# Decoder layer with experts: unchanged results made late, rows of every expert resident, weights four deep, scatter behind the next deviation

## The chip, the cores and the metric

One core of a Trainium2 chip runs the whole kernel. The metric is device time in microseconds (us), the median of several runs. The engines are named as the profile names them: PE (TensorE), DVE (VectorE), ACT (ScalarE), POOL (GpSimd), SP (SyncE, which here only issues DMAs).

## What is computed

Eight sequences of 256 tokens with 128 features pass a post-norm decoder layer in float32: self attention with relative positions (16 heads of 8), cross attention over 1601 context rows, and a layer of 8 experts of which each token takes one. Each part is added to its input and normalized:

```python
x = _layernorm(x + attn(x))            # 16 heads, relative positions
x = _layernorm(x + xattn(x, ctx))      # 1601 context rows per sequence
# experts: idx = argmax(softmax(t @ Wr)); pos = rank of the token among those of its expert
kept = pos < cap                       # cap = 1.25 * 8 * 256 / 8 = 320
h = relu(einsum('ecd,edf->ecf', ein, W1))
eout = einsum('ecf,efd->ecd', h, W2)
comb = where(kept, eout[flat], t); factor = where(kept, pmax, 1)
x = _layernorm(x + comb * factor)
```

A token that is not kept leaves as the normalization of twice itself, which needs no expert: the kernel calls this the unchanged result. It writes it for every token and later overwrites the rows of the kept ones.

## The kernel before

The kernel is written by engine: five instruction streams, each in its own order, tied by semaphores. A plan (`at(j, name, b, arg)`, lines 61 to 133) puts every job into a slot `j`; all engines go through the slots in the same order, each doing its part of a job. A slot is no time: an engine runs ahead as far as its semaphores let it. A batch (one of 8 sequences) has 52 slots: 4 quads of 4 heads times 13 context tiles; `STEPS` is 416.

In each slot PE computes two score blocks for the row maxima (`unit`, line 1037, 22 slots ahead of use, reduced by DVE at line 849), the scores proper (`scores`, line 1058, exponentiated by ACT at line 715) and the product with the values (`attend`, line 1073). Between them stand the jobs of the next batch's self attention (`wp`, `norm1`, `x1T` and others) and of the last batch's end. The maxima run 22 slots ahead, so in the last 22 slots DVE has none to reduce.

The end of batch `b` lies at slots `f0 + 2` to `f0 + 16` with `f0 = 52 (b + 1)`: output projection and second normalization (`xo`, `norm2`, into `xall`), router (`rl`, `choose`), places (`cum`, `place`), dispatch (`disp`, line 656: two indirect DMAs by POOL put the token rows with factor and number into `d_disp` in DRAM). Then the unchanged result: `stat3` (DVE, line 967: moments of two tiles of `xall`), `dev3` (POOL, line 653: a power, behind `disp` in POOL's order), `norm3` (DVE, line 969: two `tensor_scalar` into `y2`) and `prestore` (SP, line 553: a DMA to `out`). DVE goes on to the next maxima only after `norm3`.

The experts follow the last slot. Their buffers lie in `ks_raw`, the keys of the cross attention, at most three quads of it (`later`, line 259). `wload` (line 556) loads the weights of experts 0 and 1 once the first quad of the last batch is done. SP (lines 570 to 583) waits until all tokens are dispatched, loads the rows of 4 experts (three DMAs each, `load_rows`), and then, for each later expert, waits for the product that frees a weight buffer, loads weights, waits for the landed scatter that frees a row buffer, and loads rows. PE (line 1234 on) transposes rows, makes the first product (8 matmuls), the next expert's transposes, and the second product (24). ACT and DVE take relu; DVE adds the rows (`added`, line 993), takes moments, and normalizes in `result` (line 1005) once POOL has the deviation. POOL (lines 672 to 685) has, per expert, in this order: deviation, wait for the normalized result, three indirect DMAs (scatters, line 679) into `out`.

Of the kernel before, what the change touches and what calls it, by code (L numbers as in the profile page):

```python
# [5 lines left out]
def decoder_layer(nc, x, ctx_in, w_self, pos_emb, w_cross, w_router, w1, w2, out):  # L6
# [6 lines left out]
    P = 128  # L13
# [51 lines left out]
    for b in range(B):  # L65
# [80 lines left out]
    with ctx:  # L146
# [121 lines left out]

        w1s = later(2, FF)
        w2s = later(2, FT * D).rearrange("p i (f d) -> p i f d", f=FT)  # L270
# [5 lines left out]
        res = later(2, NR, D)  # L276
        st4 = later(NR, 6)
        mv4 = later(2, NR, 2)
        rs4 = later(2, NR)
        st3 = sb("st3", [P, ST, 6])  # L280
        mv3 = sb("mv3", [P, ST, 2])
        rs3 = sb("rs3", [P, ST])

# [60 lines left out]
        s_sct = sem("tokens_dispatched")  # L344
        s_ew = [sem("expert_weights_loaded_0"), sem("expert_weights_loaded_1")]
        s_ei = [sem(f"expert_rows_loaded_{i}") for i in range(NE)]
        s_et = sem("expert_rows_transposed")
# [10 lines left out]
        s_pre = sem("unchanged_results_stored")  # L358
        s_es = [sem(f"expert_results_stored_{i}") for i in range(2)]

# [67 lines left out]
        def _(sp):  # L428
# [42 lines left out]
            def load_rows(e):  # L471
                for r in range(NR):
                    n = min(P, CAP - r * P)
                    sp.dma_start(ein[0:n, e % NE, r, :], d_disp[e * CAP + r * P:e * CAP + r * P + n, :]
                                 ).then_inc(s_ei[e % NE], 16)

            def job(name, b, arg):
# [75 lines left out]
                if name == "prestore":  # L553
                    sp.wait_ge(s_un, b + 1)
                    sp.dma_start(out[b].rearrange("(t p) d -> p t d", p=P), y2[:]).then_inc(s_pre, 16)
# [25 lines left out]
            sp.wait_ge(s_pre, 16 * B)  # L581
            for i in range(2):
                sp.wait_ge(s_es[i], 16 * NR * (E // 2))

        @block.gpsimd
        def _(pool):
# [35 lines left out]
            def job(name, b, arg):  # L622
# [30 lines left out]
                if name == "dev3":  # L653
                    pool.wait_ge(s_mv3, b + 1)
                    deviation(mv3[:, :, 1], rs3[:], s_rs3, EPS / 4)
                if name == "disp":
# [14 lines left out]

            pool.wait_ge(s_pre, 16 * B)
            for e in range(E):
                pool.wait_ge(s_mv4, e + 1)
                deviation(mv4[:, e % 2, :, 1], rs4[:, e % 2], s_rs4)
                pool.wait_ge(s_res, e + 1)
                for r in range(NR):
                    n = min(P, CAP - r * P)
                    nc.gpsimd.indirect_dma_start(  # L679
                        out=out.rearrange("b s d -> (b s) d"), out_offset=bass.IndirectOffsetOnAxis(  # L680
                            ap=ein[0:n, e % NE, r, D + 1:D + 2].bitcast(i32), axis=0),
                        in_=res[0:n, e % 2, r, :], in_offset=None, bounds_check=B * S - 1,
                        oob_is_err=False).then_inc(s_es[e % 2], 16)
            for i in range(2):
                pool.wait_ge(s_es[i], 16 * NR * (E // 2))

# [111 lines left out]
        def _(dve):  # L798
# [72 lines left out]
            def job(name, b, arg):  # L871
# [42 lines left out]
                if name == "xo":  # L914
                    bank, done = wait_full(dve, name, b, arg)

                    wait_past(dve, s_pre, 16 * b)
# [47 lines left out]

            def later_job(name, b):
                if name == "stat3":
# [25 lines left out]
            def added(e):  # L993

                dve.wait_ge(s_eow, e + 1)
                for r in range(NR):
                    n = min(P, CAP - r * P)
                    last = nc.vector.scalar_tensor_tensor(
                        eo[0:n, e % 2, r, :], banks[5 + e % 2][0:n, r * D:(r + 1) * D],
                        ein[0:n, e % NE, r, D:D + 1], ein[0:n, e % NE, r, 0:D], ALU.mult, ALU.add)  # L1000
                last.then_inc(s_eo, 1)
# [3 lines left out]
            def result(e):  # L1005

                wait_past(dve, s_es[e % 2], 16 * NR * (e // 2))
                dve.wait_ge(s_rs4, e + 1)
                normalize(eo[:, e % 2], mv4[:, e % 2], rs4[:, e % 2], res[:, e % 2], range(NR)).then_inc(s_res, 1)

# [11 lines left out]
        def _(pe):  # L1022
# [211 lines left out]
            def transposes(e):  # L1234
                pe.wait_ge(s_ei[e % NE], 16 * NR * (e // NE + 1))
                wait_past(pe, s_etc, e)
                for r in range(NR):
                    w = min(P, CAP - r * P)
                    last = nc.tensor.transpose(banks[0][:, r * P:r * P + w], ein[0:w, e % NE, r, 0:D], ident[0:w, 0:w])
                last.then_inc(s_et, 1)  # L1240

            transposes(0)
            for e in range(E):
                pe.wait_ge(s_ew[e % 2], 16 * 2 * (e // 2 + 1))
                pe.wait_ge(s_etc, e + 1)
                for f in range(FT):
                    mm(banks[1 + f][:, 0:CAP], w1s[:, e % 2, f * P:(f + 1) * P], einT[:, e % 2, :]).then_inc(s_eh, 1)
                if e < E - 1:
# [4 lines left out]
                for r in range(NR):  # L1253
                    n = min(P, CAP - r * P)
                    for f in range(FT):
                        last = mm(banks[5 + e % 2][0:n, r * D:(r + 1) * D], hT[:, e % 2, f, r * P:r * P + n],
                                  w2s[:, e % 2, f, :], start=f == 0, stop=f == FT - 1)
                last.then_inc(s_eow, 1)
# [26 lines left out]
```

## Time and profile before

| | us |
|---|---|
| median of 3 runs | 1112.55 (1111.39 to 1116.8) |
| the profiled execution | 1111.06 |
| its span, first to last instruction | 1109.2 |
| mean granted TensorE clock | 0.954 of full speed |

| engine | busy us | share of the span |
|---|---|---|
| PE | 945.7 | 85% |
| DVE | 734.5 | 66% |
| ACT | 691.7 | 62% |
| POOL | 398.5 | 36% |

Busy shares are averages over stages with different limits: a lead-in of some 110 us, the loop over batches up to about 1010 us, the end of the last batch, and the experts from about 1033 us on. A line of the order of time gives start and duration in us, engine, line of the program, operation, tiles and shapes, and in brackets how long the engine was idle before it and what ended that. "issue" is time in which an engine waited for nothing that the profile shows.

### The profile page before, as it was taken

How to read it: one execution, taken by the hardware profiler on the slowest of the kernel's cores; microseconds unless marked ns; L12 is line 12 of the kernel's file. 1: busy time of each engine (PE TensorE's matmuls, PEld its weight loads, DVE VectorE, ACT ScalarE, POOL GpSimd, SP SyncE). 2: the span in 40 equal slices, each digit the busy share in tenths (PEclk: the TensorE clock that was granted, in tenths of full speed). 3: DMA queues.
4: the chain of work that ended last, by engine and by line, in shares of the span. 5: the costliest groups of instructions: out<-in, count | busy, mean ns of one | idle time of the engine just before them, and what ended most of it. 6: DMA issues, size and time to landing. Idle time of an engine off the chain costs nothing.

```text
span 1109.2 us, 23777 instructions
## 1 busy us (share of the span) xinstructions
PE 945.7 (85%) x8540; PEld 535.1 (48%) x8674; DVE 734.5 (66%) x1932; ACT 691.7 (62%) x1371; POOL 398.5 (36%) x563
## 2 busy tenths in 40 slices
PE   2466569999999999999999999999999899895674
PEld 1134336555645564556455655565556444342553
DVE  5023487778777777777777777777777877842333
ACT  1234337777777777777777777767776677674110
POOL 5445533432354235423542255235423300200245
PEclk9579799999999999999999999999999999997787
DMA  6484772665156514761476147613751112100241
GB/s 193 122 260 157 232 248 68 184 199 177 48 170 217 181 51 154 223 190 51 138 221 208 51 130 229 197 64 101 213 173 50 51 50 76 49 1 1 57 115 35
DMA packets 129847, 148.02 MB, mean 133 GB/s; under 512 B 13250, under 2 KB 115243, under 8 KB 127427
## 3 DMA queue, kind: packets, MB, share of 16 engines
q1 hardware_dynamic: 123651, 141.06, 40.7%
q10 hardware_dynamic: 4800, 3.42, 1.0%
q0 software_dynamic: 1280, 2.01, 0.5%
q8 instruction: 70, 1.15, 0.5%
q14 instruction: 46, 0.38, 0.1%
HBM read 91.28 MB, written 55.00 MB: 132 GB/s over the span
## 4 chain that ended last, share of the span: by engine, by line
PE 54%; DVE 20%; issue 6%; ACT 5%; POOL 5%; DMA 4%; SPq 3%; another core or an unknown queue 2%; ACTq 1%; POOLq 0%; DVEq 0%
PE bank L1035 49%; DVE mx L849 12%; PE bank L1091 5%; DVE zp L896 3%; ACT pr L715 2%; DMA d_rel<-qe 2%; POOL d_disp L662 1%; SPq L463 1%; DMA bias_raw<-d_rel 1%; POOL out_dram L679 1%; ACT pT L756 1%; DMA ks_raw<-in_L_ffn_W_dram 1%; ACT k L706 1%; POOL rest L387 1%
## 5 line engine op out<-in xcount | busy, mean ns | idle before, releaser
L849 DVE TENSOR_REDUCE mx<-bank 128x1 f32<-128x512 f32 x768 | 503.0, 685 | 165.0 <-PE bank L1035 106.1
L715 ACT ACTIVATE pr<-bank 128x512 f32<-128x512 f32 x832 | 479.3, 601 | 193.7 <-PE bank L1035 180.5
L1035 PE MATMUL bank<-qs,ks_raw 128*128 128x256 bf16 x1664 | 314.5, 273 | 18.6 <-issue 10.5
L1035 PE MATMUL bank<-ks_raw,qs 128*128 128x512 bf16 (+1 forms) x890 | 262.9, 331 | 29.4 <-DVE mx L849 24.3
L636 POOL TENSOR_TENSOR zp<-zp,smx 128x512 f32<-128x512 f32 x128 | 132.8, 1038 | 298.9 <-DVE smx L896 298.9
L1035 PE MATMUL bank<-pr,vb 128*9 128x256 f32 x3328 | 221.6, 380 | 0.1
L1035 PEld LDWEIGHTS bank<-qs,ks_raw 128*128 128x128 bf16 x1664 | 157.1, 98 | 106.0 <-ACT pr L715 9.6
L1035 PEld LDWEIGHTS bank<-ks_raw,qs 128*128 128x128 bf16 x1024 | 86.7, 97 | 190.7 <-DVE mx L849 119.0
L896 DVE CUSTOM_DVE_ANT_0 zp<-bank,bias_raw 128x256 f32<-128x256 f32 x256 | 97.5, 418 | 68.9 <-DMA bias_raw<-d_rel 35.8
L1035 PEld LDWEIGHTS bank<-pr,vb 128*9 128x9 f32 x3328 | 68.9, 89 | 89.7 <-issue 43.5
L756 ACT ACTIVATE pT<-bank 128x512 f32<-128x512 f32 x128 | 76.5, 598 | 28.0 <-PE bank L1091 28.0
L753 ACT COPY qe<-bank 128x512 f32<-128x512 f32 x128 | 75.7, 592 | 28.8 <-DMA d_rel<-qe 19.7
L1091 PE MATMUL bank<-ident,zp 128*128 128x128 f32 x512 | 79.5, 279 | 7.7 <-POOL zp L636 4.3
L1091 PEld LDWEIGHTS bank<-ident,zp 128*128 128x128 f32 x512 | 60.4, 144 | 14.3 <-POOL zp L636 9.0
L1035 PE MATMUL bank<-sk,sq 128*128 128x256 bf16 x256 | 50.2, 279 | 12.1 <-DMA qs<-qs 5.7
L1035 PE MATMUL bank<-estack,sq 128*128 128x256 bf16 x256 | 52.0, 287 | 9.9 <-DMA estack<-d_e 3.6
L1035 PE MATMUL bank<-ks_raw 128*128 128x128 f32 (+2 forms) x256 | 47.7, 341 | 8.7 <-DMA ks_raw<-in_L_ffn_W_dram 6.4
L617 POOL TENSOR_SCALAR rs<-mv 128x2 f32<-128x2 f32 x24 | 5.6, 235 | 114.5 <-DVE mv L832 114.4
L1035 PEld LDWEIGHTS bank<-ks_raw 128*128 128x128 f32 (+1 forms) x256 | 35.5, 187 | 17.4 <-DMA ks_raw<-in_L_ffn_W_dram 6.9
L385 POOL CAST mp<-m 8x128 bf16<-8x128 f32 x32 | 9.2, 289 | 96.0 <-ACT m L769 95.4
L385 POOL CAST kp<-k 128x400 bf16<-128x400 f32 (+1 forms) x32 | 16.5, 517 | 68.3 <-ACT k L706 68.3
L852 DVE TENSOR_REDUCE mx<-bank 128x4 f32<-128x260 f32 x64 | 26.7, 417 | 14.6 <-PE bank L1035 14.6
(178 smaller groups left out, 900.2 us busy)
## 6 DMA issues: line engine op xcount, KB each, us to landing
d_rel<-qe SPq DMA_DIRECT2D x128, 256.0 KB, 3.2
bias_raw<-d_rel SPq DMA_DIRECT2D x64, 512.0 KB, 4.6
ks_raw<-d_k SPq DMA_DIRECT2D x96, 300.8 KB
d_k<-kp SPq DMA_DIRECT2D x24, 401.0 KB, 5.5
ctxs<-in_ctx_dram SPq DMA_DIRECT2D x8, 768.0 KB, 5.4
sq<-d_sq SPq DMA_DIRECT2D x32, 144.0 KB
sk<-d_sk SPq DMA_DIRECT2D x96, 48.0 KB
qs<-d_q SPq DMA_DIRECT2D x32, 144.0 KB
```

Of the source, the lines that this page charges most:

```text
L385: e.tensor_copy(part(0), src).then_inc(s, 1)
L387: e.tensor_tensor(tmp, src, part(0), ALU.subtract).then_inc(s, 1)
L463: sp.dma_start(rows[c:KR:NP, heads].rearrange("r h s -> r (h s)"), scratch[b, :, c, heads].rearrange("d h s -> d (h s)").unsqueeze(1) .to_ ...
L636: nc.gpsimd.tensor_tensor(z, z, smx[:, arg, :].unsqueeze(2).to_broadcast([P, ST, S]), ALU.subtract).then_inc(s_sub, 1)
L715: nc.scalar.activation(pr[:, n % NPR, :], b_sc[n % 3][:, :], ACT.Exp, scale=SCALE).then_inc(s_ex, 1)
L753: nc.scalar.copy(qe[:, :, i, :], bank[:, :].rearrange("p (t s) -> p t s", t=ST)).then_inc(done, 1)
L756: nc.scalar.activation(pT[:, arg % QH, :], bank[:, :], ACT.Exp, scale=SCALE).then_inc(done, 1)
L849: nc.vector.tensor_reduce(mx4[:, h, st, c % NFC:c % NFC + 1], bank[:, 0:CH], AX, ALU.max).then_inc(s_mr, 1)
L852: nc.vector.tensor_reduce(mx4[:, g * QH:(g + 1) * QH, st, NFC], bank[:, 0:QH * RST].rearrange("p (h r) -> p h r", h=QH), AX, ALU.max).then ...
L896: last = nc.vector.tensor_tensor_reduce(out=zp[:, h % 2, st, :], in0=bank[:, st * S:(st + 1) * S], in1=bias[:, g % 2, st, h % QH, :], scal ...
L1035: return nc.tensor.matmul(dst, lhsT, rhs, start=start, stop=stop, skip_group_check=shared)
L1091: return nc.tensor.transpose(bank, src, ident[:])
```

## The change

The unchanged results of batches 0 to 6 are no longer made at each batch's end. All seven are made together in the last 19 slots: moments, one deviation over 14 columns, normalizations into a buffer of their own (`unch`, which takes the place of the self attention's `qe`), and one store. Those of batch 7 stay where they were, but SP stores them after it has issued the row loads of two experts. Every expert has its own row buffer (in `bias_raw`, the self attention's bias), so all 24 row loads are issued at once. Weights have four buffers instead of two; the first four are loaded after the second quad of the last batch, not the first. Results have three buffers instead of two. POOL takes the deviation of expert `e` before it scatters expert `e - 1`.

```diff
-        at(f0 + 14, "stat3", b)
-        at(f0 + 14, "dev3", b)
-        at(f0 + 15, "norm3", b)
-        at(f0 + 16, "prestore", b)
-    at(SLOTS * (B - 1) + TT + 1, "wload", B - 1)
+    for b in range(B - 1):
+        at(STEPS - 19 + b, "stat3", b)
+        at(STEPS - 11 + b, "norm3", b)
+    at(STEPS - 12, "dev3", 0)
+    at(STEPS - 3, "prestore", 0)
+    at(STEPS + 14, "stat3", B - 1)
+    at(STEPS + 14, "dev3", 1)
+    at(STEPS + 15, "norm3", B - 1)
+    at(SLOTS * (B - 1) + 2 * TT + 1, "wload", B - 1)
...
-        NE = 4
-        ein = later(NE, NR, DW)
+        NW, NRES = 4, 3
+        ein = bias_raw[:, 0:E * NR * DW].rearrange("p (e r d) -> p e r d", e=E, r=NR)
+        unch = qe[:].rearrange("p t h s -> p (t h s)").rearrange("p (n d) -> p n d", n=NTOK)
...
+            def store_unchanged(b0, b1):
+                sp.wait_ge(s_un, b1)
+                sp.dma_start(out[b0:b1].rearrange("b (t p) d -> p (b t) d", p=P),
+                             unch[:, b0 * ST:b1 * ST, :]).then_inc(s_pre, 16)
...
-                    sp.wait_ge(s_pv, TT * (NQ * (B - 1) + 1))
-                    for e in range(2):
+                    sp.wait_ge(s_pv, TT * (NQ * (B - 1) + 2))
+                    for e in range(NW):
                         load_weights(e, e)
...
             sp.wait_ge(s_sct, 16 * NTOK)
-            for e in range(NE):
+            wait_kept(sp, "sc", B - 1, H - 1)
+            for e in range(2):
                 load_rows(e)
+            store_unchanged(B - 1, B)
             for e in range(2, E):
-                sp.wait_ge(s_eow, e - 1)
-                load_weights(e % 2, e)
-                if e + NE - 2 < E:
-                    sp.wait_ge(s_eo, e - 1)
-                    sp.wait_ge(s_es[e % 2], 16 * NR * (e // 2))
-                    load_rows(e + NE - 2)
+                load_rows(e)
+            for e in range(NW, E):
+                sp.wait_ge(s_eow, e - NW + 1)
+                load_weights(e % NW, e)
...
-            pool.wait_ge(s_pre, 16 * B)
-            for e in range(E):
-                pool.wait_ge(s_mv4, e + 1)
-                deviation(mv4[:, e % 2, :, 1], rs4[:, e % 2], s_rs4)
+            def scatter(e):
                 pool.wait_ge(s_res, e + 1)
                 for r in range(NR):
...
+            pool.wait_ge(s_pre, 16 * 2)
+            for e in range(E):
+                pool.wait_ge(s_mv4, e + 1)
+                deviation(mv4[:, e % 2, :, 1], rs4[:, e % 2], s_rs4)
+                if e:
+                    scatter(e - 1)
+            scatter(E - 1)
...
                 if name == "stat3":
-                    moments(xall[:, b * ST:(b + 1) * ST, 0:D], st3, mv3, s_mv3, range(ST))
+                    if b == 0:
+                        wait_kept(dve, "sc", B - 1, H - 1)
+                    moments(xall[:, :, 0:D], st3, mv3, s_mv3, tiles)
                 if name == "norm3":
-                    dve.wait_ge(s_rs3, b + 1)
-                    normalize(xall[:, b * ST:(b + 1) * ST, 0:D], mv3, rs3, y2, range(ST)).then_inc(s_un, 1)
+                    if b == 0:
+                        for c in range(2):
+                            dve.wait_ge(s_rel[(NQ - 1) % 2][c], 32 * (2 * (B - 1) + (NQ - 1) // 2 + 1))
+                    dve.wait_ge(s_rs3, 2 if b == B - 1 else 1)
+                    normalize(xall[:, :, 0:D], mv3, rs3, unch, tiles).then_inc(s_un, 1)
...
-                wait_past(dve, s_es[e % 2], 16 * NR * (e // 2))
+                wait_past(dve, s_es[e % NRES], 16 * NR * (e // NRES))
```

## Rows read from the trace of the kernel before

**Rows 1.** Busy time by stretch: length, engines, granted clock, DMA share, GB/s.
```profile
600.00:700.00 100.00, 94.52 (x918) 54.42 (x927) 76.14 (x198) 73.35 (x147) 40.46 (x58) 1.00 0.45 143
```

**Rows 2.** Order of time on PE, loop: start, duration, operation, idle before.
```profile
315.19 0.30 PE L1035 MATMUL bank<-ks_raw,qs 128*128 128x65 bf16 x4 [1.29 <-DVE mx L849]
319.35 0.44 PE L1091 MATMUL bank<-ident,x 128*128 128x128 f32 x2 [0.54 <-DVE x L837]
...
766.63 0.30 PE L1035 MATMUL bank<-ks_raw,qs 128*128 128x65 bf16 x4 [1.17 <-DVE mx L849]
...
963.39 0.30 PE L1035 MATMUL bank<-ks_raw,qs 128*128 128x65 bf16 x4 [0.50 <-DVE mx L849]
```

**Rows 3.** Order of time on DVE, end of batch 0.
```profile
310.04 0.48 DVE L829 BATCH_NORM_STATS2 st<-xall 128x6 f32<-128x128 f32 x2
...
313.93 0.60 DVE L837 TENSOR_SCALAR y<-xall,mv,rs 128x128 f32<-128x128 f32 x2 [1.33 <-POOL rs L620]
```

**Rows 4.** Order of time on POOL, the same stretch.
```profile
311.84 0.98 POOL L662 DMA_INDIRECT d_disp<-xall,slots  x1 [0.30 <-issue]
```

**Rows 5.** Chain that ended last, end of batch 5: start, duration, what.
```profile
870.87 0.40 DVE st L829 x2
871.29 0.25 DVE mv L832 x2
...
873.26 0.51 DVE y L837 x2
```

**Rows 6.** Order of time in the expert stage, PE and DVE.
```profile
1046.13 5.39 PE L1035 MATMUL bank<-ks_raw 128*128 128x128 f32 x32 [0.25 <-DVE ks_raw L990]
...
1052.15 3.04 PE L1035 MATMUL bank<-ks_raw 128*128 128x128 f32 x24 [0.21 <-issue]
...
1058.12 3.51 PE L1035 MATMUL bank<-ks_raw 128*128 128x320 f32 x8 [2.94 <-DMA ks_raw<-in_L_ffn_W_dram]
...
1091.43 3.04 PE L1035 MATMUL bank<-ks_raw 128*128 128x128 f32 x24 [0.63 <-ACT ks_raw L795]
...
1096.12 0.32 DVE L832 BATCH_NORM_AGGREGATE ks_raw<-ks_raw 128x2 f32<-128x6 f32 x3
```

**Rows 7.** Waits of SP's queue from 1000 us: total, times, longest.
```profile
SPq L579 <- DMA out_dram<-ks_raw: 22.8, 4, 9.0
```

**Rows 8.** Chain that ended last, the last expert on POOL.
```profile
1097.70 0.28 POOL ks_raw L617
...
1099.97 0.51 issue
...
1103.39 0.93 POOL out_dram L679
```

**Rows 9.** Order of time around the last 22 slots: ACT, PE, DVE.
```profile
979.41 0.37 ACT L719 COPY ob<-bank 128x256 f32<-128x256 f32 x1
...
995.59 0.61 PE L1035 MATMUL bank<-qs,ks_raw 128*128 128x256 bf16 x4
...
1013.13 0.26 DVE L866 RECIPROCAL orec<-bank 128x16 f32<-128x16 f32 x1 [27.42 <-PE bank L1091]
```

**Rows 10.** POOL's instructions by line: duration ns least/median/most, first and last start.
```profile
L620 POOL TENSOR_TENSOR ks_raw<-ks_raw,minus_half x8: 882/885/889, 1045.5 to 1098.1; 128x3 f32<-128x3 f32 x8
...
L679 POOL DMA_INDIRECT out_dram<-ks_raw x24: 921/966/1109, 1048.2 to 1103.4; - x24
```

**Rows 11.** Order of time between the last dispatch and the first expert.
```profile
1027.38 0.97 POOL L662 DMA_INDIRECT d_disp<-xall,slots  x1 [0.30 <-issue]
...
1030.53 6.37 SPq L474 DMA_DIRECT2D ks_raw<-d_disp  x12
1033.61 0.99 PE L1239 MATMUL bank<-ident,ks_raw 128*128 128x128 f32 x3 [10.17 <-DMA ks_raw<-d_disp]
```

**Rows 12.** DMA rate, 950 to 970 us in 40 slices.
```profile
GB/s 0 0 0 0 0 0 0 0 0 0 0 0 0 0 0 0 33 283 323 326 265 244 290 334 160 77 34 170 92 0 0 33 0 0 0 4 0 4 4 0
```

**Rows 13.** DMA issues from 1028.2 us on: median us to landing.
```profile
d_disp<-xall,slots POOLq DMA_INDIRECT x1, 2.2
```

More of the change, by code:

```diff
@@ L267, in later @@
                                                   **dict(zip(names, shape)))
-        w1s = later(2, FF)
-        w2s = later(2, FT * D).rearrange("p i (f d) -> p i f d", f=FT)
-        NE = 4
-        ein = later(NE, NR, DW)
+        NW, NRES = 4, 3
+        w1s = later(NW, FF)
+        w2s = later(NW, FT * D).rearrange("p i (f d) -> p i f d", f=FT)
         einT = later(2, CAP)
@@ L275, in decoder_layer @@
         eo = later(2, NR, D)
-        res = later(2, NR, D)
+        res = later(NRES, NR, D)
         st4 = later(NR, 6)
@@ L344, in decoder_layer @@
         s_sct = sem("tokens_dispatched")
-        s_ew = [sem("expert_weights_loaded_0"), sem("expert_weights_loaded_1")]
-        s_ei = [sem(f"expert_rows_loaded_{i}") for i in range(NE)]
+        s_ew = [sem(f"expert_weights_loaded_{i}") for i in range(NW)]
+        s_ei = [sem(f"expert_rows_loaded_{e}") for e in range(E)]
         s_et = sem("expert_rows_transposed")
@@ L358, in decoder_layer @@
         s_pre = sem("unchanged_results_stored")
-        s_es = [sem(f"expert_results_stored_{i}") for i in range(2)]
+        s_es = [sem(f"expert_results_stored_{i}") for i in range(NRES)]
         def wait_full(eng, name, b, arg=0):
@@ L570, in _ @@
             sp.wait_ge(s_sct, 16 * NTOK)
[L571 removed]
+            wait_kept(sp, "sc", B - 1, H - 1)
+            for e in range(2):
                 load_rows(e)
+            store_unchanged(B - 1, B)
             for e in range(2, E):
[L574 to L583 removed]
+                load_rows(e)
+            for e in range(NW, E):
+                sp.wait_ge(s_eow, e - NW + 1)
+                load_weights(e % NW, e)
+            sp.wait_ge(s_pre, 16 * 2)
+            for i in range(NRES):
+                sp.wait_ge(s_es[i], 16 * NR * len(range(i, E, NRES)))
         @block.gpsimd
@@ L653, in job @@
                 if name == "dev3":
-                    pool.wait_ge(s_mv3, b + 1)
-                    deviation(mv3[:, :, 1], rs3[:], s_rs3, EPS / 4)
+                    n0, n1 = ((B - 1) * ST, NTOK) if b else (0, (B - 1) * ST)
+                    pool.wait_ge(s_mv3, B if b else B - 1)
+                    deviation(mv3[:, n0:n1, 1], rs3[:, n0:n1], s_rs3, EPS / 4)
                 if name == "disp":
@@ L680, in _ @@
                         out=out.rearrange("b s d -> (b s) d"), out_offset=bass.IndirectOffsetOnAxis(
[L681 to L685, printed above, removed]
+                            ap=ein[0:n, e, r, D + 1:D + 2].bitcast(i32), axis=0),
+                        in_=res[0:n, e % NRES, r, :], in_offset=None, bounds_check=B * S - 1,
+                        oob_is_err=False).then_inc(s_es[e % NRES], 16)
+            pool.wait_ge(s_pre, 16 * 2)
[5 more added lines that the diff above has]
+            scatter(E - 1)
+            for i in range(NRES):
+                pool.wait_ge(s_es[i], 16 * NR * len(range(i, E, NRES)))
         @block.scalar
@@ L1234, in transposes @@
             def transposes(e):
-                pe.wait_ge(s_ei[e % NE], 16 * NR * (e // NE + 1))
+                pe.wait_ge(s_ei[e], 16 * NR)
                 wait_past(pe, s_etc, e)
@@ L1238, in transposes @@
                     w = min(P, CAP - r * P)
-                    last = nc.tensor.transpose(banks[0][:, r * P:r * P + w], ein[0:w, e % NE, r, 0:D], ident[0:w, 0:w])
+                    last = nc.tensor.transpose(banks[0][:, r * P:r * P + w], ein[0:w, e, r, 0:D], ident[0:w, 0:w])
                 last.then_inc(s_et, 1)
@@ L1256, in _ @@
                         last = mm(banks[5 + e % 2][0:n, r * D:(r + 1) * D], hT[:, e % 2, f, r * P:r * P + n],
-                                  w2s[:, e % 2, f, :], start=f == 0, stop=f == FT - 1)
+                                  w2s[:, e % NW, f, :], start=f == 0, stop=f == FT - 1)
                 last.then_inc(s_eow, 1)
```

24 lines of the change are left out of this document (12 added, 12 removed).

## The prediction

> **What bounds the kernel now.** I read the busy table by stretches first. In the middle of the run TensorE (PE) is busy 94.52 of 100 us at full granted clock, VectorE (DVE) 76.14, ScalarE (ACT) 73.35, GpSimd (POOL) 40.46 [rows 1]. So time is won where PE stands still. The next view is the order of time on PE, looking only for the idle time noted at a line's end. In each of batches 0 to 4 there is one stall of over a microsecond, always at the 65-column score block after the projection of the next batch's self attention: five of them, 1.29 us (the first) to 1.17 us (the last), the three between 1.15, 1.16 and 1.15, in sum 5.92 us [rows 2]. Each ends on "DVE mx", a reduction by DVE; so what did DVE do? In its own order of time it sat idle for 1.33 us before the normalization that writes the unchanged results (norm3), waiting for POOL [rows 3], and POOL was still issuing the two dispatch scatters, the second from 311.84 us for 0.98 us, before it could take the deviation (dev3) [rows 4]. The chain is: dispatch on POOL, dev3 behind it, norm3 on DVE, the maxima behind norm3, PE. Batches 5 and 6 have no such wait, but in batch 5 the chain of what ended last runs on DVE through stat3 and norm3 themselves [rows 5], and in batch 6 PE idles 0.50 us [rows 2].
>
> Then the end of the run: at which instructions does PE wait in the expert stage, and what is the last chain? PE waits for weights, as at 1058.12 us (2.94 us) [rows 6]. The SyncE queue (SP), which issues those weights, stood 22.8 us in four waits for a result scatter to land, with the next weights queued behind [rows 7]. The last chain is POOL: deviation, DVE's normalization, then the scatters, 4.35 us from 1099.97 to the end of the last at 1104.32 [rows 8], and so for each expert.
>
> **Part 1, stat3, dev3, norm3 and the store leave batches 0 to 6.** Removed from each batch in the loop: two statistics and two aggregates on DVE (0.48 us and some 0.25 us), two normalizations (0.60 us) [rows 3, 5], one two-column deviation on POOL, one DMA on SP. The 5.92 us of PE stalls end on exactly this, so I count them all. What is late next: POOL's dev1 and DVE's norm1, which PE already waits for 0.54 us at 319.35 [rows 2]. That wait stays, since between the last reduction's input and norm1 nothing is removed; it can't take the place of the one removed because DVE reaches that point earlier by its 1.3 us wait and 1.3 us of work. For batch 5 the chain holds 0.40 + 0.25 us of moments and 0.51 us of normalization [rows 5]; at most 1.16 us, at least 0; I take 0.6, the middle, since another DVE step may fill the chain. Batch 6: PE's 0.50 us [rows 2]. Sum of the loop: 5.92 + 0.6 + 0.5 = 7.0 us. Bounds: 8.5 us if DVE's lighter load also shortens smaller stalls, 3 us if half of each stall comes back later.
>
> The work goes behind the last maxima. DVE's idle time there is the cover: 27.42 us up to 1013.13, so it starts at 985.7 [rows 9]. It needs seven moments at 0.75 us (5.3 us), seven normalizations at 0.60 us (4.2 us), and in between a deviation of 14 columns: three columns take 0.885 us [rows 10], so at most 14 x 0.295 = 4.1 us plus 0.4. Together 14 us, to about 1000. Cost nothing; without the cover 9.5 us of DVE. The added waits of DVE (the last self-attention scores kept, the relative scores stored) were met long before. The store of seven batches is one DMA of 0.92 MB; at the loop's 143 GB/s [rows 1] that is 6.4 us, to about 1007; POOL's wait for it stands before the first expert's deviation, near 1044. Nothing.
>
> **Part 2, the weights.** Four experts' weights instead of two are loaded, one quad later, since the four now lie where two quads' keys were. That quad's output is copied at 979.41 [rows 9]. Eight issues: 12 row loads take SP 6.37 us [rows 11], so 0.53 us each, 4.2 us. Queued behind them on SP are the maxima rows of the last quad, which PE needs at 995.59 [rows 9]. The transfer is 2.1 MB: at the 265 to 334 GB/s at which two experts' weights came before [rows 12] 7.5 us, done by 988; at 143 GB/s [rows 1] 14.7 us, and with 2 us to land, 996.1, half a microsecond late. Cost 0 to 0.5 us; I take 0, since the first rate is that of the same load into a quiet queue.
>
> **Part 3, start of the experts.** Now SP stores batch 7 before it loads the rows, and so waits for dev3 and norm3. The last dispatch scatter, begun at 1027.38 [rows 11], lands 2.2 us later [rows 13], at 1029.6; the first row load starts at 1030.53 [rows 11]. With the store behind two experts' rows the load can start at about 1029.7: gain 0.8 us, and PE's first transposes move from 1033.61 [rows 11] with it. All 24 row loads follow: 24 x 0.53 + 0.4 = 13 us of SP, to 1043, in expert order, so each lands before its use; the weights of expert 4, queued behind, may not be loaded before some 1042 and are wanted after 1060.
>
> **Part 4, the expert loop.** Without SP's waits for landed scatters and with weights four deep, PE keeps the pace that it has where it does not wait: 1046.13 to 1052.15, 6.02 us per expert [rows 6]. Expert 1's second product starts at 1046.13 - 0.8 = 1045.33, expert 7's at 1045.33 + 6 x 6.02 = 1081.45 (before: 1091.43 [rows 6]). DVE's moments of it end 5.0 us after that (1091.43 to 1096.44 [rows 6]): 1086.45.
>
> POOL's loop is the other candidate. Before, deviation (0.28 us, a gap and a power of 0.885 us: 1.25 us [rows 8, 10]), normalization (about 0.9 us, three where two take 0.60 [rows 3]) and scatter (4.35 us) stood in a row, with the handing over some 6.6 us. With scatter e-1 behind deviation e, the normalization is off it: 1.25 + 4.35 = 5.6 us, under PE's 6.02, so PE paces the stage. After expert 7's moments POOL still has its deviation, scatter 6 and scatter 7: 1086.45 + 1.25 + 4.35 + 4.35 = 1096.4. Before, the last scatter ended at 1104.32 [rows 8]: gain 7.9 us. The 4.35 us open with 0.51 us of issue before the first DMA instruction [rows 8], which may run while POOL still computes, as the result is ready by then: up to 1.0 us more. I take 8.2. A third result buffer costs nothing; a scatter has two experts' time to land.
>
> One thing the trace of before can't show: there, POOL's scatter never runs beside the expert normalization, as it waits for it. Now the normalization of e-1 (0.9 us) falls beside scatter e-2. The 24 scatter instructions took 921 to 1109 ns [rows 10], beside other DVE work and beside none. So each scatter costs 0 more (the nearest rows: other work beside it) to 0.9 us more (it waits for the whole normalization); I take 0 and keep the other as a rival. The Trainium skill (SBUF — State Buffer, "The 'DVE blocks DMA' trap (SWDGE)") speaks against the change here: a GpSimd-issued DMA can't get its descriptors written while DVE holds the port pair that both share, and a later section names tensor_scalar, the normalization's kind, among the operations that can take it. Its example grows from about 620 to 3100 ns; an estimate by that page, 2.5 us more on each of 24, would be 60 us of POOL. The spread of the rows does not show it for the DVE work that ran beside the scatters so far.
>
> **Sum.** Loop 7.0 + tail 8.2 = 15.2 us. The profiled execution took 1111.06 us, so 1095.9; it lay 1.5 us under the median of the runs (1112.55), so on their scale 1097.
>
> **The rivals.**
> (a) The normalization holds up each scatter for its 0.9 us. POOL's loop is 6.5 us and paces the stage: deviation 1 starts at 1050.3 (1045.33 + 5.0), + 7 x 6.5 + 4.35 = 1100.2; the tail gains 4.1, the sum 11.1: 1101. For it: never yet side by side. Against: the even durations [rows 10].
> (b) The five stalls come back as other waits (norm1, the maxima). Only the tail counts: 1112.5 - 8.2 = 1104. For it: PE waits for norm1 4 us behind each [rows 2]. Against: DVE has idle time just before norm3 [rows 3].
> (c) Slower: the scatter instructions take twice their time beside the now denser DVE work. POOL's loop becomes 5.6 + 3 x 0.97 = 8.5 us; the last scatter would end at 1050.3 + 7 x 8.5 + 7.25 = 1117, 13 us later than before, less the 7.0 of the loop: 1118. It decides from a loop of 8.1 us on, 0.83 us more per instruction; the longest of 24 was 0.14 above the median [rows 10].
> (d) The change does not do what it says: the weights in front of the maxima rows or the denser DMAs stall PE as much as is won. About 1111. Against: 16 us between the load and the use [rows 9].
>
> **How the numbers follow.** Forecast 0.72, at 1097, own range 1092 to 1100; (a) 0.12; (b) 0.09; (c) 0.03; (d) 0.04. The range goes from 1092 (8.5 + 8.9 us gained, and a little) to 1104, which takes in (a) and (b). This kernel's measurement can tell about 0.5%, 5.5 us. Faster by more: forecast, (a), (b): 0.93; same: 0.04; slower: 0.03.
>
> **What would show it.** In the profile after: no PE wait over 1 us on "DVE mx" behind the projection; norm3 of batches 0 to 6 between 986 us and 1000 less the loop's gain; no PE wait for weights, expert products 6.0 us apart; POOL's deviation straight after a scatter; scatter instructions still near 0.97 us. Wrong would be: scatter instructions over 1.2 us, a PE wait for the maxima rows at the last quad, or a new wait for norm1 of over 1.5 us.

## The result and the profile after

| | before | after |
|---|---|---|
| median of runs, us | 1112.09 (4 runs) | 1095.69 (4 runs, 1093.28 to 1098.62) |
| ratio, 95% interval | | 0.9845 [0.9807, 0.9883] |
| the profiled execution, us | 1111.06 | 1094.36 |
| its span, us | 1109.2 | 1091.1 |
| mean granted TensorE clock | 0.954 | 0.959 |

The forecast was 1097 with a range of 1092 to 1104 and the sign "faster". The median lies inside, 1.3 us below the forecast.

Two marks on PE split the difference of the two traces: the transposes of the last attention output ("ident,ob"), which end the loop, and the end of the last scatter. The first moved from 1012.44 to 1003.79 us, 8.65 us. From there to the second it is 91.88 us before and 82.36 us after, 9.52 us. The sum, 18.2 us, is the difference of the spans (18.1); the time of the profiled execution fell by 16.7, since 3.3 us instead of 1.9 lie outside the span. The two lines of the first mark (start, duration, operation; in brackets the idle time before it and what ended it), before and after:

```profile
1012.44 0.66 PE L1091 MATMUL bank<-ident,ob 128*128 128x128 f32 x4 [0.49 <-ACT ob L719]
1003.79 0.66 PE L1117 MATMUL bank<-ident,ob 128*128 128x128 f32 x4 [0.49 <-ACT ob L739]
```

**The loop.** PE's order of time in the changed kernel, batch 0, at the place of [rows 2]:

```profile
313.24 0.61 PE L1061 MATMUL bank<-wT,soT 128*128 128x128 f32 x4
313.69 0.28 PE L1061 MATMUL bank<-ks_raw,qs 128*128 128x65 bf16 x4
...
315.70 0.27 PE L1117 MATMUL bank<-ident,nmx 128*8 128x128 f32 x1
...
317.81 0.44 PE L1117 MATMUL bank<-ident,x 128*128 128x128 f32 x2 [0.75 <-DVE x L857]
```

The 65-column block follows the projection with no idle time, where 1.29 us stood. The wait for norm1's `x` is now 0.75 us instead of 0.54. The x1T transposes (the last line) come every 111.34 us instead of 112.86 (means over batches 1 to 4).

The work that left the loop, in DVE's and then POOL's order of time (the counterpart of the idle 27.42 us of [rows 9]):

```profile
984.86 3.68 DVE L857 TENSOR_SCALAR qe<-xall,bias_raw 128x128 f32<-128x128 f32 x14 [3.21 <-POOL bias_raw L633]
1004.48 0.26 DVE L886 RECIPROCAL orec<-bank 128x16 f32<-128x16 f32 x1 [15.95 <-PE bank L1117]
```

```profile
981.74 0.28 POOL L630 TENSOR_SCALAR bias_raw<-bias_raw 128x14 f32<-128x14 f32 x1 [1.51 <-DVE bias_raw L852]
982.10 2.63 POOL L633 TENSOR_TENSOR bias_raw<-bias_raw,minus_half 128x14 f32<-128x14 f32 x1
```

All seven batches are normalized by 988.54, and DVE still stands idle for 15.95 us after that: the cover was there, with room.

**Weights, rows and stores.** DMA issues in SP's order of time:

```profile
970.75 0.36 SPq L477 DMA_DIRECT2D ks_raw<-in_L_ffn_W_dram  x1
...
974.22 0.43 SPq L478 DMA_DIRECT2D ks_raw<-in_L_ffn_W_dram  x1
978.92 2.16 SPq L565 DMA_DIRECT2D qs<-mp  x3
...
1020.65 3.04 SPq L483 DMA_DIRECT2D bias_raw<-d_disp  x6
1023.74 0.59 SPq L488 DMA_DIRECT2D out_dram<-qe  x1
1024.37 10.68 SPq L483 DMA_DIRECT2D bias_raw<-d_disp  x18
```

The eight weight issues are over 4.3 us before the maxima rows (`qs<-mp`) are ready, so the maxima rows don't wait behind them. And SP's waits from 1000 us on (in all, times, longest), the counterpart of [rows 7]:

```profile
SPq L596 <- DMA out_dram<-ks_raw,bias_raw: 34.3, 1, 34.3
...
SPq L477 <- PE bank L1061: 13.4, 3, 5.2
```

The waits for landed scatters between experts are gone; the one left is the last wait of the kernel.

**The experts.** PE's order of time, with the transposes of the first expert's rows, its first product, and second products:

```profile
1023.56 0.98 PE L1265 MATMUL bank<-ident,bias_raw 128*128 128x128 f32 x3 [9.10 <-DMA bias_raw<-d_disp]
1025.15 4.24 PE L1061 MATMUL bank<-ks_raw 128*128 128x320 f32 x8 [0.61 <-ACT ks_raw L812]
...
1036.12 5.39 PE L1061 MATMUL bank<-ks_raw 128*128 128x128 f32 x32 [0.25 <-DVE ks_raw L1016]
...
1072.25 3.04 PE L1061 MATMUL bank<-ks_raw 128*128 128x128 f32 x24 [0.63 <-ACT ks_raw L815]
```

From expert 1 to expert 7 that is 36.13 us, 6.02 each, with no wait for weights. Before it was 45.30 us (1046.13 to 1091.43 [rows 6]). Of the 9.17 us between, 6.4 are PE's two waits for weights, 2.94 us at 1058.12 and 3.44 at 1075.01. The rest goes with the clock: it was granted at 0.70 to 0.73 on average in the six us from each of these two products on, and their 8 matmuls took 3.51 and 3.34 us where they take 2.42 at the full clock (e4, e7). Behind the last moments the changed kernel takes 1.03 us more (8.91, against 7.88 from 1096.44 to 1104.32 [rows 6, 8]), since expert 6's scatter still stands ahead of expert 7's. POOL's end, the counterpart of [rows 8], and DVE's moments and normalization that go with it:

```profile
1077.34 0.23 POOL L630 TENSOR_SCALAR ks_raw<-ks_raw 128x3 f32<-128x3 f32 x1 [1.02 <-DVE ks_raw L852]
1077.66 0.88 POOL L633 TENSOR_TENSOR ks_raw<-ks_raw,minus_half 128x3 f32<-128x3 f32 x1
1078.75 1.10 POOL L691 DMA_INDIRECT out_dram<-ks_raw,bias_raw  x1 [0.20 <-issue]
...
1085.23 0.92 POOL L691 DMA_INDIRECT out_dram<-ks_raw,bias_raw  x1 [0.30 <-issue]
```

```profile
1076.93 0.31 DVE L852 BATCH_NORM_AGGREGATE ks_raw<-ks_raw 128x2 f32<-128x6 f32 x3
1078.65 0.87 DVE L857 TENSOR_SCALAR ks_raw<-ks_raw 128x128 f32<-128x128 f32 x3 [1.40 <-POOL ks_raw L633]
```

The scatter of expert 6 (from 1078.75) and the normalization of expert 7 (1078.65) now run side by side. POOL waits 1.02 us for expert 7's moments, and 0.96 to 1.04 us for those of experts 2 to 6: PE paces the stage. The scatter instructions as a group (duration in ns, least, median, most; [rows 10] had 921/966/1109):

```profile
L691 POOL DMA_INDIRECT out_dram<-ks_raw,bias_raw x24: 915/967/1151, 1042.6 to 1085.2; - x24
```

### The profile page after: what moved, and what is told of

It reads as the page before. It is cut to its first block and busy times, and to the rows that moved or that the text cites. A ratio compares the mean times of both kernels' runs of the same rounds, so it can differ in the third digit from the quotient of the medians.

```text
span 1091.1 us, 23750 instructions
## 1 busy us (share of the span) xinstructions
PE 940.6 (86%) x8540; PEld 533.2 (49%) x8674; DVE 736.9 (68%) x1932; ACT 691.4 (63%) x1371; POOL 394.7 (36%) x551
## 3 DMA queue, kind: packets, MB, share of 16 engines
q8 instruction: 69, 1.13, 0.4%
## 5 line engine op out<-in xcount | busy, mean ns | idle before, releaser
L1117 PEld LDWEIGHTS bank<-ident,zp 128*128 128x128 f32 x512 | 60.1, 143 | 15.2 <-POOL zp L649 8.8
L1061 PE MATMUL bank<-ks_raw 128*128 128x128 f32 (+2 forms) x256 | 45.0, 329 | 2.8 <-issue 1.0
```

The lines of the kernel that those rows point to most:

```text
L1061: return nc.tensor.matmul(dst, lhsT, rhs, start=start, stop=stop, skip_group_check=shared)
L1117: return nc.tensor.transpose(bank, src, ident[:])
```

## The experiments

Three marks are read from each kernel's profile: `ob`, the loop's end as above; T, the start of the first expert's transposes; E, the end of the last scatter. The lead-in before the loop differs between profiled executions: the projection of batch 0 (`wT,soT`) starts anywhere from 312.15 to 315.64 us, whatever the edit. The medians of four or five runs may move with it; that is not shown, as one execution of each kernel was profiled. So for the loop the distance from batch 0's x1T transposes to `ob` is used, which the lead-in does not touch; it agrees within 0.3 us in all kernels without the stall. The ratio of a row goes by runs of the kernel before that were taken along with it, with medians between 1110.67 and 1112.09, so it isn't the quotient of the medians in this table.

| kernel | median, us | ratio to before [95%] | x1T to `ob` | `ob` to T | T to E |
|---|---|---|---|---|---|
| before | 1112.09 | 1 | 693.09 | 21.17 | 70.71 |
| after | 1095.69 | 0.9845 [0.9807, 0.9883] | 685.98 | 19.77 | 62.59 |
| after, again (e9) | 1093.12 | 0.9843 [0.9825, 0.986] | 686.07 | 20.30 | 62.77 |
| only the late results (e1) | 1102.08 | 0.9928 [0.9897, 0.9959] | 686.06 | 21.07 | 71.37 |
| only `norm3` three slots later (e2) | 1103.73 | 0.9938 [0.9919, 0.9957] | 686.24 | 21.04 | 71.00 |
| only the experts' part (e3) | 1102.48 | 0.9933 [0.9916, 0.9949] | 693.10 | 19.70 | 62.61 |
| after, old order on POOL (e4) | 1096.51 | 0.9881 [0.9864, 0.9899] | 686.07 | 19.95 | 64.50 |
| after, weights two deep (e5) | 1095.07 | 0.9858 [0.984, 0.9875] | 686.08 | 19.78 | 62.51 |
| after, 32 copies beside the scatters (e6b) | 1094.47 | 0.9849 [0.9821, 0.9876] | 686.03 | 20.24 | 62.91 |
| after, deviation off POOL (e7) | 1089.99 | 0.981 [0.9793, 0.9828] | 686.05 | 19.93 | 59.61 |
| e7 again (e11) | 1090.61 | 0.982 [0.9807, 0.9834] | 686.05 | 20.42 | 59.52 |
| e7 and 24 idle matmuls (e8) | 1089.45 | 0.9804 [0.9786, 0.9821] | 686.06 | 19.88 | 59.82 |
| e7 and 36 + 2 idle matmuls (e10) | 1089.08 | 0.9806 [0.9793, 0.982] | 686.06 | 21.07 | 57.20 |

### The two halves, each alone (e1, e3)

e1 is the kernel before with the late unchanged results (batch 7's store stays ahead of the rows):

```diff
-        at(f0 + 14, "stat3", b)
-        at(f0 + 14, "dev3", b)
-        at(f0 + 15, "norm3", b)
-        at(f0 + 16, "prestore", b)
+    for b in range(B - 1):
+        at(STEPS - 19 + b, "stat3", b)
+        at(STEPS - 11 + b, "norm3", b)
+    at(STEPS - 12, "dev3", 0)
+    at(STEPS - 3, "prestore", 0)
...
```

> The kernel before with one part of the change alone: the unchanged results of batches 0 to 6 are made behind the last maxima; experts, weights, rows and scatters stay as before. In the changed kernel the transposes after the last batch's cross attention start at 1003.79 us against 1012.44, 8.65 us earlier. My theory (the loop's PE stalls on DVE, which waits for POOL's deviation behind the dispatch scatter, are won and stay won): the same mark at 1003.8 within 0.5 us, time 8 to 9 us under the kernel before. Rival (the parts need each other, other waits come back in the loop or in the expert stage): under 5 us.

e3 is the changed kernel with these same lines put back into every batch, into `y2` and with a store for each; the experts' part is that of after.

> The changed kernel with the unchanged results back in the loop: resident rows, four weight buffers, scatter behind the next deviation, late store of batch 7 stay. Theory (both halves add up): the loop as before, from the last batch's output transposes to the end of the last scatter 82.4 us as in the changed kernel (before: 91.9), so 9 to 10 us under the kernel before. Rival (a part of the tail's gain comes from the loop's): under 7 us.

e1 took 8.6 us off the median before of its chip (1110.67 to 1102.08), e3 8.2 (to 1102.48). Together 16.8; the whole change, measured twice, took off 16.4 (1112.09 to 1095.69) and 17.9 (1110.97 to 1093.12). The halves add, and neither hides the other. By the marks each half moves its own stretch: e1's loop is that of after, and its way from T to E is that of before, 0.7 us longer; with e3 it is the other way round. Two forecasts missed. e1's mark lies at 1003.00 instead of 1003.8, as its projection of batch 0 starts 0.87 us sooner than that of after. e3 was to win 9 to 10 us and won 8.2 by the medians, while its way from `ob` to E is the forecast one, 82.31 us against 82.4.

e3's PE shows the stall with everything else of the change in place:

```profile
313.40 0.61 PE L1046 MATMUL bank<-wT,soT 128*128 128x128 f32 x4
315.30 0.30 PE L1046 MATMUL bank<-ks_raw,qs 128*128 128x65 bf16 x4 [1.29 <-DVE mx L861]
...
317.56 0.27 PE L1102 MATMUL bank<-ident,nmx 128*8 128x128 f32 x1 [0.23 <-DVE nmx L871]
...
319.46 0.44 PE L1102 MATMUL bank<-ident,x 128*128 128x128 f32 x2 [0.53 <-DVE x L849]
```

Beside the lines of after this prices a stall. From the projection's start to the 65-column block it is 1.90 us here and 0.45 after: 1.45, not the 1.29 of the bracket. The bracket counts from the modelled end of the projection; the matmul behind it would have started 0.16 us before that end. With the 0.23 us before `nmx` gone and the wait for `x` 0.22 longer, the whole stretch from the projection to x1T is 6.06 here and 4.57 after, 1.49 us.

### Is it DVE's work or its wait (e2)

```diff
-        at(f0 + 15, "norm3", b)
-        at(f0 + 16, "prestore", b)
+        at(f0 + 18, "norm3", b)
+        at(f0 + 19, "prestore", b)
```

The kernel before with nothing but this: DVE does the same work in every batch, the normalization three slots later.

> The kernel before with the same work in the loop, only the normalization of the unchanged result two to three slots later than the deviation that it waits for, and its store behind it. Theory that the wait is the cost (DVE stands idle 1.2 to 1.3 us for POOL in batches 0 to 4): the PE stalls of 1.15 to 1.29 us vanish, 5 to 7 us won. Theory that DVE's work itself is the cost (1.35 us per batch): the same time as before, within 1.5 us, with the stalls moved to another place.

PE's order of time at the same place, and below it DVE's:

```profile
315.64 0.61 PE L1035 MATMUL bank<-wT,soT 128*128 128x128 f32 x4
316.09 0.29 PE L1035 MATMUL bank<-ks_raw,qs 128*128 128x65 bf16 x4
...
320.21 0.44 PE L1091 MATMUL bank<-ident,x 128*128 128x128 f32 x2 [0.74 <-DVE x L837]
```

```profile
319.24 0.91 DVE L837 TENSOR_SCALAR x<-y,mv,rs 128x128 f32<-128x128 f32 x2
...
320.68 0.59 DVE L837 TENSOR_SCALAR y<-xall,mv,rs 128x128 f32<-128x128 f32 x2
```

The normalization (the last line) finds its deviation ready and does not wait; the five stalls are gone. The distance from x1T to `ob` is 686.24, 6.85 us under that of before, where the whole move gives 7.11. The batches run 111.50 us apart, against 111.34 after. So `norm3` at its old place, in front of the maxima and of norm1, cost 1.36 us per batch (112.86 less 111.50), and the same work further back costs 0.16. Over batches 1 to 4 that is 0.6 us; behind the last x1T mark e2 is 0.4 us shorter than after (132.65 and 133.04), which leaves the 0.26 between 6.85 and 7.11. How the 1.36 us divides is not shown: the wait (1.20 to 1.21 us in batches 1 to 4) and the 0.60 us of the normalization left that place together, since in e2 the normalization comes behind norm1. The amount of work as the main cost is ruled out. The median of e2 is 1.7 us above that of e1. Their profiled executions differ by 3.1 us (1105.24 and 1102.11), and in these the projection of batch 0 starts 3.3 us apart (315.64 and 312.37): lead-in, which the edit does not touch.

### Scatter order on POOL (e4)

```diff
-                if e:
-                    scatter(e - 1)
-            scatter(E - 1)
+                scatter(e)
```

> The changed kernel with POOL's old order: deviation of an expert, then its own scatter. Theory: POOL's loop becomes deviation 1.2, handing over 0.1, normalization 0.87, opening 0.8, scatters 3.6, in sum 6.5 to 6.6 us, over PE's 6.02: the last scatter ends 8 x 6.55 = 52.4 us after the first moments, against 51.0 in the changed kernel, so 1 to 2 us slower than it. Rival (the new order carries most of the tail's gain): 5 us or more slower than the changed kernel.

POOL's last expert in e4:

```profile
1084.87 1.10 POOL L691 DMA_INDIRECT out_dram<-ks_raw,bias_raw  x1 [1.77 <-DVE ks_raw L855]
```

Between deviation and scatter POOL stands for 1.77 us, for the normalization and its own issue. Its loop is 6.62 us long (1078.25 to 1084.87), so POOL paces the stage and PE slips: its last second products start 6.63 us apart (1066.90 and 1073.53, the last after 1.25 us of idle time). T to E is 64.50 instead of 62.59 and 62.77: the order is worth 1.7 to 1.9 us of the 8.1 us that this stretch gained. In the medians it is barely seen: the interval of e4 lies above that of e9 but overlaps that of the first measurement of after.

### Depth of the weights (e5)

```diff
-        NW, NRES = 4, 3
+        NW, NRES = 2, 3
```

> The changed kernel with two weight buffers instead of four; every expert's rows stay resident, so SP has no wait for a landed scatter between the weights. Theory (not the depth but the scatter waits in front of the weights made PE stand): weights need 3.8 us from issue to landing and have 6.0, one expert; at most the second pair, issued behind the row loads at about 1035 us, comes late, under 0.5 us; the time is that of the changed kernel within 1 us. Rival (the depth is what pays): stalls of 3 us at several experts, 5 us or more.

PE's last two second products in e5:

```profile
1065.19 5.39 PE L1061 MATMUL bank<-ks_raw 128*128 128x128 f32 x32 [0.21 <-issue]
1071.21 3.04 PE L1061 MATMUL bank<-ks_raw 128*128 128x128 f32 x24 [0.63 <-ACT ks_raw L815]
```

T to E is 62.51 us, the same as after, and the second products stand 6.02 us apart with no wait for weights. What held the weights before was not their two buffers but the landed scatters that SP waited for with the loads queued behind [rows 7]. Resident rows removed that; four buffers add nothing measurable. The third result buffer and the late store of batch 7 were not taken out alone.

### DVE work beside the scatters (e6b)

The changed kernel, with four copies of 128x384 that nobody reads behind each expert's normalization:

```diff
+                for _ in range(4):
+                    then(nc.vector.tensor_copy(bias_raw[:, 3264:3264 + NR * D],
+                                               eo[:, e % 2].rearrange("p r d -> p (r d)")))
```

> The changed kernel with four extra copies of 128x384 from SBUF to SBUF on DVE behind every expert's normalization, one behind the other, so that DVE is at work beside most of POOL's scatter instructions; nothing uses the copies. Theory (DVE's work beside a scatter does not lengthen it here): scatter instructions stay at 0.92 to 1.15 us, median 0.97, the time within 2 us of the changed kernel. Rival (the copies hold the port that the scatter needs to write its descriptors): scatter instructions beside a copy grow by up to the copy's duration, some 0.3 to 0.5 us each, POOL's loop passes PE's 6.02 us per expert, 3 us or more slower.

DVE and POOL in e6b side by side, and the group of its scatters:

```profile
1067.81 1.16 POOL L691 DMA_INDIRECT out_dram<-ks_raw,bias_raw  x1 [0.20 <-issue]
1069.28 0.97 POOL L691 DMA_INDIRECT out_dram<-ks_raw,bias_raw  x1 [0.30 <-issue]
```

```profile
1067.72 0.87 DVE L857 TENSOR_SCALAR ks_raw<-ks_raw 128x128 f32<-128x128 f32 x3 [0.55 <-POOL ks_raw L633]
1068.51 1.56 DVE L1037 COPY bias_raw<-ks_raw 128x384 f32<-128x384 f32 x4
```

```profile
L691 POOL DMA_INDIRECT out_dram<-ks_raw,bias_raw x24: 912/968/1165, 1043.7 to 1086.4; - x24
```

DVE is busy from 1067.72 to 1070.07 while two scatters are issued, and they take 1.16 and 0.97 us, where after has 1.10 and 0.97. The median of all 24 is 968 ns against 967. On the first of three 0.06 us is left, and one second scatter took 1.13 us. The first of three takes 1.09 to 1.11 us before as well, where no normalization runs beside it, and 0.97 to 0.99 where POOL's work before it is a scatter and not a deviation (the last expert's in after, experts 1 to 7 in e7). From issue to landing the scatters take 2.3 us before, 2.2 after and 2.3 in e6b (medians).

### A version without POOL's deviation (e7, e9, e11)

With POOL's loop reduced to scatters, the last expert needs no scatter of the one before ahead of its own. ACT takes the square root, DVE the reciprocal:

```diff
-                pool.wait_ge(s_mv4, e + 1)
-                deviation(mv4[:, e % 2, :, 1], rs4[:, e % 2], s_rs4)
-                if e:
-                    scatter(e - 1)
-            scatter(E - 1)
+                scatter(e)
...
+                nc.scalar.activation(rs4[:, e % 2], mv4[:, e % 2, :, 1], ACT.Sqrt, bias=eps1[:, 0:1]).then_inc(s_rs4, 1)
...
+                then(nc.vector.reciprocal(rs4[:, e % 2], rs4[:, e % 2]))
```

> The changed kernel with the experts' deviation taken off POOL: ACT takes the square root, DVE the reciprocal, POOL only scatters, each expert's own result as soon as it is there. In the changed kernel POOL has 8.9 us of work behind the last moments (1077.25 to 1086.15). Theory (the tail after PE's last product is POOL's): behind the last moments come a square root and a reciprocal of 0.25 us each, the normalization 0.9 us, an opening of 0.8 us and one expert's scatters of 3.6 us, in sum 6.0 us: 2.5 to 3.5 us faster than the changed kernel. Rival (ACT's function load or the handing over eats it, or the scatters alone pace the stage): within 1 us of the changed kernel.

Beside it on the same chip ran the changed kernel once more, and later e7 once more:

> The changed kernel itself, for comparison on the same chip with the three variants: 1094 to 1098 us, the last scatter's end 82.4 us behind the start of the last batch's output transposes.

> The kernel with ACT's square root again, beside the one with idle matmuls: 1089 to 1091 us, first product of expert 0 in 4.2 to 4.6 us.

ACT, DVE and POOL at e7's end:

```profile
1077.68 0.30 ACT L810 ACTIVATE ks_raw<-ks_raw,eps 128x3 f32<-128x3 f32 x1 [5.54 <-DVE ks_raw L858]
```

```profile
1078.08 0.18 DVE L1041 RECIPROCAL ks_raw<-ks_raw 128x3 f32<-128x3 f32 x1 [0.43 <-ACT ks_raw L810]
1078.29 0.86 DVE L863 TENSOR_SCALAR ks_raw<-ks_raw 128x128 f32<-128x128 f32 x3
```

```profile
1079.94 0.97 POOL L693 DMA_INDIRECT out_dram<-ks_raw,bias_raw  x1 [2.16 <-DVE ks_raw L863]
```

From the moments' end to the last scatter's end it is 5.77 us (1077.64 to 1083.41), where after needs 8.91 (1077.24 to 1086.15). The terms of the forecast add to 5.8, not to the 6.0 that it gives as their sum. T to E falls by 3.0 us, the median by 3.1 (1093.12 to 1089.99), and e11 repeats it at 1090.61. e9 itself fell outside its forecast: 1093.12 instead of 1094 to 1098, and 83.07 us from `ob` to E instead of 82.4.

### PE at full clock for the first product (e8, e10)

The granted clock is 0.50 in after from 1014 to 1023 us, while PE waits for the dispatch, and the first product of 8 matmuls takes 4.24 us. e8 is e7 with 24 matmuls of 512 columns, whose result nobody reads, ahead of the first transposes; e10 has 36 and two more behind the transposes:

```diff
+            idle(36)
...
+            idle(2)
```

> The kernel with ACT's square root, with 24 idle matmuls of 512 columns on PE between the last router product and the first expert's transposes, where PE otherwise stands idle for 9 us and starts expert 0 at half clock. Theory (expert 0 is slow by the clock alone: first product 4.2 us against 2.4 us for the others, transposes 0.98 against 0.59): 2 to 2.5 us faster than the same kernel without them. Rival (first product waits for data, or the idle matmuls run over into the experts' time): no gain or slower.

> As the kernel with 24 idle matmuls, but with 36, so that PE does not fall idle for the 2.7 us before the first expert's transposes, and two more between these and the first product, where PE waits 0.6 us for the copied rows. In the kernel with 24 the granted clock was full from 1019 to 1022 us, and half again from 1025 to 1031, behind the gap. Theory (the gap is what lost the clock): the first expert's product takes 2.4 to 3.0 us instead of 4.6, 1 to 2 us faster than the kernel with the square root alone. Rival (the clock falls here whatever PE does before, or the idle matmuls delay the transposes): no gain.

e8's PE, and its stretches (length; busy time of PE, PEld, DVE, ACT, POOL; granted clock, DMA share, GB/s):

```profile
1015.44 6.64 PE L1068 MATMUL bank<-estack 128*128 128x512 bf16 x24
1024.78 0.88 PE L1272 MATMUL bank<-ident,bias_raw 128*128 128x128 f32 x3 [2.70 <-DMA bias_raw<-d_disp]
1026.27 4.60 PE L1068 MATMUL bank<-ks_raw 128*128 128x320 f32 x8 [0.61 <-ACT ks_raw L816]
```

```profile
1019.00:1022.00 3.00, 3.00 (x15) 1.18 (x12) 0.34 (x2) 0.00 (x0) 2.24 (x4) 1.00 0.10 33
...
1025.00:1028.00 3.00, 2.39 (x7) 1.35 (x6) 0.00 (x0) 0.72 (x2) 0.00 (x0) 0.50 0.52 130
```

The idle matmuls raise the clock, but they end 2.70 us before the rows arrive, the clock falls back to its lower level (1.2 of 2.4 GHz) and the first product takes 4.60 us. e8's forecast, 2 to 2.5 us faster, missed: T to E is 59.82, against 59.61 in e7. In e10 they last until the rows are there:

```profile
1015.10 10.19 PE L1068 MATMUL bank<-estack 128*128 128x512 bf16 x36
1025.13 0.58 PE L1272 MATMUL bank<-ident,bias_raw 128*128 128x128 f32 x3
...
1026.32 2.39 PE L1068 MATMUL bank<-ks_raw 128*128 128x320 f32 x8
```

```profile
1024.00:1027.00 3.00, 2.93 (x14) 1.48 (x13) 0.00 (x0) 0.42 (x1) 0.00 (x0) 1.00 0.56 137
```

The first product takes 2.39 us and T to E is 2.3 to 2.4 us shorter than in e7 and e11, but `ob` to T is 21.07 against 19.93 and 20.42. Some of the gain goes there. SP's first row loads in e10:

```profile
1021.43 3.04 SPq L484 DMA_DIRECT2D bias_raw<-d_disp  x6
```

From there to the transposes at 1025.13 it is 3.70 us, against 3.08 in e7 and 3.05 in e11, where PE waits for the rows: by this the idle matmuls run on for some 0.6 us after the rows are there, and the transposes stand behind them. The rest of the difference to e7, 0.5 us, lies ahead of the dispatch, where e11 has it too. The median is 1089.08, 1.5 us under e11 on the same chip; the intervals of the two ratios overlap. From `ob` to E it is the shortest here (78.27 us, against 79.54 in e7, 79.70 in e8 and 79.94 in e11); its ratio, 0.9806 [0.9793, 0.982], does not part it from e8.

## Why the prediction was right, point by point

The mechanism of both parts held, and both gains were sized too small: by the marks the change won 18.2 us, where 15.2 had been forecast (8.65 for 7.0 in the loop, 9.52 for 8.2 behind it). That the median lies only 1.3 us off is in part luck: in the profiled execution of after 1.4 us more lie outside the span than before, and the first median of after is 2.6 us above the second (e9).

**Loop: right in mechanism, too small.** The chain dispatch, dev3, norm3, maxima, PE was the cause: taking norm3 out (e1), or only moving it three slots back (e2), removes all five stalls. The term "five stalls, 5.92" was mis-sized: read from x1T to x1T, batches 1 to 4 gained 1.52 us each (112.86 less 111.34) and batch 0 1.48 (from its projection, 6.05 and 4.57), in sum 7.56. The idle time in brackets leaves out the overlap that a matmul loses when it cannot follow the one before at once (0.16) and a second, smaller wait behind the stall, 0.23 before `nmx`. The forecast's "0.54 stays" was off by 0.21 the other way. The next x1T mark moved by another 0.49 and `ob` by another 0.54, where 0.6 and 0.5 were taken for batches 5 and 6. With the lead-in, 0.06 earlier, that is the 8.65 us; 7.0 had been forecast, with 8.5 as the upper bound.

"DVE reaches that point earlier by its 1.3 us wait and 1.3 us of work" joined two things. e2 shows that it was not the amount of DVE's work, which costs 0.16 us per batch where it does not stand in front of the maxima; it does not part the wait from the 0.60 us of normalization behind it.

**The late work: right.** Done by 988.5, against about 1000 less the loop's gain, so 991 by the measured 8.65. The normalizations cost 3.68 us for 14 tiles, under the 4.2, and the deviation 2.99 us with its first step, under the 4.5.

**Weights: right, no cost.** Their eight issues end at 974.65, 4.3 us before the maxima rows that stand behind them.

**Start of the experts: right in sign, 0.6 too small.** `ob` to T fell by 1.40 us. The row loads start 0.90 us sooner after the dispatch (0.8 forecast), the rows take 0.17 less from issue to use, and the serial end of the last batch 0.33 less; the last two were not foreseen, and e9, with 0.87 in all, shows that they are within what two executions differ by.

**Expert loop: right, PE paces it** at the forecast 6.02 us. The forecast got the worth of the waits for weights right by taking the whole distance of a loop without a wait: the bracketed idle time alone would have given 6.4 of the 9.17 us. The last expert's end was mis-sized: from its moments' end to the last scatter 8.91 us instead of 1.25 + 4.35 + 4.35 = 9.95, of which the forecast took off 0.3. The opening of a scatter is 0.20 us instead of 0.51 and more before its first instruction, because what it waits for is ready; the forecast had this as its bound "up to 1.0 us more", and the run took all of it. Start (0.6) and end (0.7) make up the 1.3 us between 8.2 and 9.52.

**The rivals.** (a) and (c), scatters held by DVE, fell: the median scatter takes 967 ns in after and 968 in e6b, and the first of three, the one beside the normalization, 1.10 to 1.15 us in after (1.09 to 1.11 before, beside none). The rule that was weighed there, of the Trainium skill (SBUF — State Buffer, "The 'DVE blocks DMA' trap (SWDGE)"), names a float32 `tensor_copy` from SBUF to SBUF as work that keeps a GpSimd-issued DMA from getting its descriptors written. The trace does not agree for this case: neither tensor_scalar on 128x128 nor such copies of 128x384 held a scatter for their duration, and at most 0.06 us was left on the first of three. The measurement decides. (c)'s mark, a loop of 8.1 us, leaves the last scatter at its old 4.35 us; with that lengthened too, it is 7.8. (b), the stalls come back elsewhere, fell: 0.21 of 1.5 us came back. (d) fell: the weights were issued before the maxima rows were made.

Why four-deep weights were credited at all: the forecast named them together with resident rows as what lets PE keep its pace. e5 shows that the rows do it without the deeper weights.

## What to carry to other kernels

When an in-order engine stalls another one, look first for the instruction that waits itself: moving it a few slots further back (two lines, e2) gave 6.85 of the 7.11 us that moving its work out of the loop gave. Price a stall from mark to mark across what follows it, not from the idle time in the bracket alone: the stalls of 1.15 to 1.29 us were worth 1.5, and two waits of 6.4 us for weights 9.2, with the clock that fell behind them. When a queue shows long waits, ask which wait stands ahead of the late transfer before adding buffers for it.

## What the runs showed of the hardware

- POOL stands idle for 1.77 us ahead of an indirect DMA that waits for DVE (0.86 of it the normalization, e4) and for 0.20 when the wait is already met (after); between the three of one expert it is 0.30 in either case.
- The deviation's power on POOL grows with its columns, less than in proportion: 0.72 us for 2, 0.885 for 3, 2.63 for 14. For 3 columns a square root on ACT (0.30) and a reciprocal on DVE (0.18) are shorter; ACT's table for it was loaded once, in 1.28 us, at 1035.80, off the path.
- The granted clock fell from 1.00 to 0.50 after PE had stood idle for 2.70 us (e8), and stayed at 1.00 through the transposes when matmuls ran up to them (e10): 2.39 against 4.17 to 4.60 us for the same eight matmuls. In the kernel before it fell in the same way behind waits of 2.94 and 3.44 us.
